# A two-layer transformer block on eight cores: four staging buffers instead of two in three weight loads, and eight buffer clears moved to an earlier place

## The chip, the cores and the metric

The kernel runs on all 8 cores of one Trainium2 chip. The batch has 8 sequences, and each core computes one of them, with no exchange between cores. The time is the device time, in microseconds (us), of the slowest core; lower is better.

## The reference

Input `x` is (8, 4096, 1024) in f32. Two layers are computed, each of which adds an attention and a second block to a residual stream, from the same normalised input. Cut to what matters:

```python
xn = layernorm(x)                                   # layer 0
q  = rms_norm((xn @ Wq) per head of 64)             # 16 heads
kv = xn @ Wkv                                       # 1024 -> 128
k  = rms_norm((kv @ Wk) per head of 32);  v = (kv @ Wv) per head of 32
p  = softmax(causal(q[..., :32] @ k.T / 8))
a0 = pad(p @ v, 32 zeros per head) @ Wo             # attention of layer 0
f0 = xn + second_block(xn)   # layernorm, q/k/v of nested widths, full attention, 8 heads of 128
x1 = x + a0 + f0
xn1 = layernorm(x1)                                 # layer 1
q, k, v = xn1 @ w_q, xn1 @ w_k, xn1 @ w_v           # 16 query heads, 4 key/value heads, rotary
a1 = softmax(q @ k.T / 8) @ v @ w_o                 # full attention, T = 4096
f1 = sigmoid(xr @ W_r) * (relu(xk @ W_k)**2 @ W_v)  # xr, xk: mixes of xn1 with its shift by one token
out = x1 + a1 + f1
```

## The kernel before

One class (`Bld`, from L28) collects the instructions of every engine in a list in program order; each engine then runs its own list, and waits on counting semaphores. Three things in it set the order of the work around the change:

- Every operation of DVE (VectorE), ACT (ScalarE) and POOL (GpSimd) waits for the one before it on the same engine and raises that engine's count. `b.cnt["ve"]` is, at the moment that a line of Python runs, the count that DVE reaches after everything given to it so far.
- `b.ld` issues a load on SP's queue (SyncE), `b.st` a store on POOL's. SP works strictly in order: while one load waits for its semaphore, all later loads stand behind it.
- `b.scope()` opens a memory scope; closing it (`close()`) emits a barrier at which all five engines wait for one another and for all loads and stores.

The stages run one after another, and barriers part them. Layer 0's attention is `emit_l0a`: q projection (from L325), `kvT` (L397), then the scope `esK` for K and V, here called the K pass (from L409 to L500), then the scope `esA` with the attention proper (from L506), then the scope `esO` with the output projection (from L609). `emit_l0ffn` computes the second block of layer 0, whose attention has 64 windows (8 heads by 8 query windows of 512). `emit_assembly_ln` adds up and normalises. `emit_l1a` is layer 1's attention: scope `esP` (from L1182) with the q, k and v projections and the rotary turn, scope `esA` with the attention (64 windows), scope `esO` (from L1444) with the output projection. `emit_l1ffn_final` is the last block.

A weight matrix comes in through `_cast_load` (L234): it is loaded in chunks of 128 rows as f32 into a staging buffer (issue at L244) and cast to bf16 into its own place by DVE (L248). A 1024x1024 matrix has 8 chunks of 512 KB; the two 1024x256 matrices of layer 1 have 8 chunks of 128 KB each. There are two staging buffers, used in turn. The load of a chunk waits for the cast that last read its buffer:

```python
castc = [b.cnt["ve"]] * len(stages)      # at the start: everything given to DVE so far
...
    waits=[("ve", castc[sb_])], slot=slots[sb_])
```

The first matmul behind such a load waits for DVE's count after all its casts, so no matmul starts while chunks are still outstanding. The last block has a loader of its own, `wload` (L1516 to L1531), that does the same work with four staging buffers for three 1024x1024 matrices, 24 chunks in one run.

`aoTs` (L508) are eight bf16 buffers of 128x4096 that hold the transposed attention output of layer 0. Only 64 of the 128 partitions of each are written later, so all are cleared by DVE (L509) at the start of `esA`. Behind the clears stand, on SP's queue, the load of `Epair` (L518), which waits for DVE's count at that point, and the four causal masks (L523); a DVE `nop` (L526) waits for these loads, and the first window's work on DVE follows.

Of the kernel before, what the change touches and what calls it, by code (L numbers as in the profile page):

```python
# [9 lines left out]
F32 = mybir.dt.float32  # L10
BF16 = mybir.dt.bfloat16
# [4 lines left out]
T = 4096  # L16
# [215 lines left out]


def _cast_load(b, es, name, dram_ap, rows, cols, stage, slot=6, scale=None,  # L234
               stage2=None, slot2=7):
    n = rows // 128
    out = b.sb(name + "_b", [128, n * cols], BF16, es)
    stages = [stage, stage2] if stage2 is not None else [stage]
    slots = [slot, slot2] if stage2 is not None else [slot]
    castc = [b.cnt["ve"]] * len(stages)  # L240
    for c in range(n):
        sb_ = c % len(stages)
        stg = stages[sb_]
        ld = b.ld(lambda e, c=c, stg=stg: e.dma_start(  # L244
            out=stg[:, 0:cols], in_=dram_ap[128 * c:128 * c + 128, :]),
            waits=[("ve", castc[sb_])], slot=slots[sb_])
        if scale is None:
            castc[sb_] = b.ve(lambda e, c=c, stg=stg: e.tensor_copy(  # L248
                out[:, cols * c:cols * c + cols], stg[:, 0:cols]),
                waits=[ld], inc="ve")  # L250
        else:
            castc[sb_] = b.ve(lambda e, c=c, stg=stg: e.tensor_scalar(
                out[:, cols * c:cols * c + cols], stg[:, 0:cols], scale, None,
                OP.mult),
                waits=[ld], inc="ve")
    return out
# [35 lines left out]
def emit_l0a(b, consts, caps, xnT, es_xnT, a0_dram, nrm_dram, dbg=None):  # L292
# [4 lines left out]
    es_main = b.scope()  # L297
# [15 lines left out]
    stage = b.sb("l0a_stage", [128, 512], F32, esQ)  # L313
    stageB = b.sb("l0a_stageB", [128, 512], F32, esQ)
# [10 lines left out]
    ptx_evac = [b.cnt["ve"], b.cnt["ve"]]  # L325
    for half in range(2):
        wq_b = _cast_load(b, esQ, f"l0a_wq{half}",
                          caps["wq"][:, 512 * half:512 * half + 512], 1024, 512, stage,
                          stage2=stageB)
        pq_free = [b.cnt["ve"], b.cnt["ve"]]  # L330
        ars = {}
        for tl in range(NT + 1):
# [24 lines left out]
            if tl >= 1:  # L357
# [17 lines left out]
                for jj in range(2):  # L375
                    for a in range(4):
# [12 lines left out]
                    waits=[("pe", tp)])  # L389

    wkv_b = _cast_load(b, esQ, "l0a_wkv", caps["wkv"], 1024, 128, stage,
                       stage2=stageB)
    ve_prev = b.cnt["ve"]
# [11 lines left out]
                       waits=[("pe", pe_kv)], inc="ve")  # L405
    esQ.close()
    es_xnT.close()

    esK = b.scope()  # L409
    stage2 = b.sb("l0a_stage2", [128, 512], F32, esK)  # L410
    wk_b = _cast_load(b, esK, "l0a_wk", caps["wk"], 128, 512, stage2)
    wv_b = _cast_load(b, esK, "l0a_wv", caps["wv"], 128, 512, stage2)
    qg = b.sb("l0a_qg", [1, 64], F32, esK)
# [90 lines left out]
        return  # L504

    esA = b.scope()  # L506
    aoTs = [b.sb(f"l0a_aoT{s}", [128, T], BF16, es_main, side="right") for s in range(8)]
    for s in range(8):  # L508
        b.ve(lambda e, s=s: e.memset(aoTs[s][:], 0.0))  # L509
    PS = b.ps("l0a_PS", [128, 2048], F32, esA)  # L510
    PAV = [b.ps(f"l0a_PAV{p}", [128, 512], F32, esA) for p in range(2)]
    PB2 = b.ps("l0a_PB2", [128, 512], F32, esA)
# [20 lines left out]
    for j in range(4):  # L533
        for w in range(NW):
            for p in range(2):
# [23 lines left out]
                for kt in range(ktn):  # L559
# [27 lines left out]
                    if pending is not None:  # L587
# [19 lines left out]
    es_qkv.close()  # L607

    esO = b.scope()  # L609
    stage3 = b.sb("l0a_stage3", [128, 1024], F32, esO)  # L610
    stage3B = b.sb("l0a_stage3B", [128, 1024], F32, esO)
    wo_b = _cast_load(b, esO, "l0a_wo", caps["wosel"], 1024, 1024, stage3,
                      stage2=stage3B)
    PO = b.ps("l0a_PO", [128, 1024], F32, esO)
    PTf = [b.ps(f"l0a_PTf{i}", [128, 128], F32, esO) for i in range(2)]
    of32 = [b.sb(f"l0a_of32_{i}", [128, 512], F32, esO) for i in range(2)]
# [554 lines left out]
def emit_l1a(b, consts, caps, xnT1, qT1f, a1_dram, nrm_dram):  # L1171
    es_main = b.scope()
# [7 lines left out]
    b.ve(lambda e: e.memset(Kn[:], 0.0))  # L1180

    esP = b.scope()  # L1182
    stage = b.sb("l1_stage", [128, 1024], F32, esP)
    stageB = b.sb("l1_stageB", [128, 1024], F32, esP)
    cos4 = b.sb("l1_cos4", [128, T], F32, esP)
    sin4 = b.sb("l1_sin4", [128, T], F32, esP)
    lc = b.ld(lambda e: e.dma_start(out=cos4[:], in_=caps["cos4"][:]), slot=0)
    ls = b.ld(lambda e: e.dma_start(out=sin4[:], in_=caps["sin4"][:]), slot=1)
    wq1_b = _cast_load(b, esP, "l1_wq", caps["wq1"], 1024, 1024, stage,
                       stage2=stageB)  # L1190
    wk1_b = _cast_load(b, esP, "l1_wk", caps["wk1"], 1024, 256, stage,
                       stage2=stageB)
    wv1_b = _cast_load(b, esP, "l1_wv", caps["wv1"], 1024, 256, stage,
                       stage2=stageB)
    P1m = []
    P2m = []
    for v in range(2):
# [164 lines left out]
    for idx, (jp, v, w) in enumerate(wins):  # L1362
# [61 lines left out]
        for ii in range(2):  # L1424
# [17 lines left out]
    es_kv.close()  # L1442

    esO = b.scope()  # L1444
    stage3 = b.sb("l1_stage3", [128, 1024], F32, esO)
    stage3B = b.sb("l1_stage3B", [128, 1024], F32, esO)
    wo1_b = _cast_load(b, esO, "l1_wo", caps["wo1"], 1024, 1024, stage3,
                       stage2=stage3B)
    PO = b.ps("l1_PO", [128, 1024], F32, esO)
    PTf = [b.ps(f"l1_PTf{i}", [128, 128], F32, esO) for i in range(2)]  # L1450
    of32 = [b.sb(f"l1_of32_{i}", [128, 512], F32, esO) for i in range(2)]
# [276 lines left out]
def build_program():  # L1728
# [45 lines left out]
    with b.ctx:  # L1774
# [23 lines left out]
        if upto.startswith("B") or upto >= "C":  # L1798
            emit_l0a(b, consts, caps, xnT, es_xnT, a0_dram, nrm_dram)
        else:  # L1800
            es_xnT.close()
# [12 lines left out]
        if upto >= "F" and not upto.startswith("B"):  # L1814
            emit_l1a(b, consts, caps, xnT1, qT1f, a1_dram, nrm_dram)
# [85 lines left out]
```

How the kernel before makes its waits and increments, by code:

```python
        def run(e):  # L65
            for sh, v in w:
                e.wait_ge(sh, v)
            r = fn(e)
            if incsem is not None:
                r.then_inc(incsem, n)
# [36 lines left out]
                def run(en):  # L107
                    for sname, v in waits:
                        self.maxwait[sname] = max(self.maxwait[sname], v)
                        en.wait_ge(self.sem[sname], v)
```

## Time and profile before

| | us |
|---|---|
| median of 2 runs | 15308.09 |
| the two runs | 15295.56 and 15320.61 |
| the profiled execution: its own time | 15289.7 |
| its span on the slowest core (core 4) | 15288.1 |
| spans of the 8 cores | 15237.7 to 15288.1 |

The profiled execution is another one beside these two, seen on the slowest of its cores; its own time is 1.6 us over its span. All rows below are from it, and their times count from the span's start. In a timeline row the bracket gives how long the engine had been idle before the instruction, and behind the arrow what ended the idle time. SPq stands for SP's issue of a transfer. The granted clock is that of TensorE, as a share of 2.4 GHz: 0.50 is its level of 1.2 GHz, 1.00 its level of 2.4 GHz.

### The profile page before, as it was taken

How to read it: one execution, taken by the hardware profiler on the slowest of the kernel's cores; microseconds unless marked ns; L12 is line 12 of the kernel's file. 1: busy time of each engine (PE TensorE's matmuls, PEld its weight loads, DVE VectorE, ACT ScalarE, POOL GpSimd, SP SyncE). 2: the span in 40 equal slices, each digit the busy share in tenths (PEclk: the TensorE clock that was granted, in tenths of full speed). 3: DMA queues.
4: the chain of work that ended last, by engine and by line, in shares of the span. 5: the costliest groups of instructions: out<-in, count | busy, mean ns of one | idle time of the engine just before them, and what ended most of it. 6: DMA issues, size and time to landing. Idle time of an engine off the chain costs nothing.

```text
span 15288.1 us, 129772 instructions; the slowest of 8 cores (15237.7 to 15288.1 us)
## 1 busy us (share of the span) xinstructions
PE 10185.3 (67%) x32166; PEld 2799.6 (18%) x32166; DVE 4261.5 (28%) x6881; ACT 4759.5 (31%) x4360; POOL 242.8 (2%) x456
## 2 busy tenths in 40 slices
PE   2322777778625588888731446888888888887566
PEld 1100222222210022222210112212121212122222
DVE  5456222221254421111135332111111111112354
ACT  0001555555000034444400001555554555552000
POOL 0000000000000000000010000000000000000000
PEclk8555555555656688888855555555555555555677
DMA  1000000000111100000044000000000000000111
GB/s 50 6 3 3 1 1 1 1 1 1 44 55 40 37 15 11 11 14 11 10 144 145 10 10 3 2 3 2 3 2 3 2 3 2 3 2 28 66 66 61
DMA packets 113302, 335.26 MB, mean 22 GB/s; under 512 B 17082, under 2 KB 37115, under 8 KB 111358
## 3 DMA queue, kind: packets, MB, share of 16 engines
q1 hardware_dynamic: 74752, 201.59, 4.2%
q0 software_dynamic: 37888, 125.37, 2.2%
q8 instruction: 352, 5.77, 0.2%
q14 instruction: 310, 2.54, 0.1%
HBM read 201.56 MB, written 125.34 MB: 21 GB/s over the span
## 4 chain that ended last, share of the span: by engine, by line
PE 62%; DVE 23%; issue 7%; DMA 4%; ACT 2%; DVEq 1%; SPq 0%; ACTq 0%; POOL 0%; PEldq 0%; POOLq 0%
PE l_PS L1402 9%; PE l_PAV L1377 7%; PE l_PSM L1386 7%; PE l0a_PAV L548 5%; PE l0a_PS L567 5%; PE l0f_PS L966 4%; PE l0f_PSM L948 4%; PE l0f_PAV L937 3%; DVE l0a_recip L599 1%; DVE l_recip L1434 1%; DVE l0f_rrow L992 1%; PE l0a_PQ L338 1%; PE l_PO L1461 1%; PE l0a_PO L628 1%; PE g_PV L1635 1%
## 5 line engine op out<-in xcount | busy, mean ns | idle before, releaser
L1411 ACT ACTIVATE l_PT<-l_PS,l_cb 128x1024 bf16<-128x1024 f32 x2048 | 2280.7, 1114 | 2185.8 <-PE l_PS L1402 2179.9
L1402 PE MATMUL l_PS<-l_qw,l_kT 64*128 64x512 bf16 x4096 | 1638.0, 593 | 6.4 <-DMA l_qw<-qT1f 6.4
L573 ACT ACTIVATE l0a_PTexp<-l0a_PS,l0a_cb 128x1024 bf16<-128x1024 f32 x1152 | 1282.4, 1113 | 1154.5 <-PE l0a_PS L567 1148.6
L1377 PE MATMUL l_PAV<-l_PT,l_V 128*64 128x512 bf16 x4096 | 1310.7, 634 | 415.2 <-DVE l_PAV L1366 390.4
L975 ACT ACTIVATE l0f_PT<-l0f_PS,l0f_cb 128x1536 bf16<-128x1536 f32 (+1 forms) x704 | 1057.3, 1502 | 1146.0 <-PE l0f_PS L966 1139.9
L548 PE MATMUL l0a_PAV<-l0a_PTexp,l0a_V 128*33 128x512 bf16 x2304 | 856.8, 587 | 538.7 <-DVE l0a_PAV L537 298.7
L1386 PE MATMUL l_PSM<-l_PT,cs_onescol_bf 128*1 128x512 bf16 x4096 | 1209.0, 586 | 0.0
L1421 DVE COPY l_pavc<-l_PAV 128x512 f32<-128x512 f32 x64 | 44.3, 692 | 3705.6 <-PE l_PSM L1386 3705.6
L567 PE MATMUL l0a_PS<-l0a_qT_all,l0a_kT_all 32*128 32x512 bf16 x2304 | 914.4, 593 | 2.1 <-POOLq L98 2.1
L966 PE MATMUL l0f_PS<-l0f_qw,l0f_kTh 128*128 128x512 bf16 x2048 | 665.3, 446 | 7.8 <-DMA l0f_kTh<-kT0f 7.8
L937 PE MATMUL l0f_PAV<-l0f_PT,l0f_V 128*128 128x512 bf16 x2048 | 600.6, 403 | 48.6 <-ACT l0f_PT L975 48.0
L1402 PEld LDWEIGHTS l_PS<-l_qw,l_kT 64*128 64x128 bf16 x4096 | 413.0, 101 | 1159.3 <-issue 968.7
L582 DVE TENSOR_TENSOR l0a_PTexp<-l0a_PTexp,cs_mask 128x1024 bf16<-128x1024 bf16 x256 | 177.3, 693 | 1533.0 <-ACT l0a_PTexp L573 1530.5
L948 PE MATMUL l0f_PSM<-l0f_PT,cs_onescol_bf 128*1 128x512 bf16 x2048 | 591.5, 398 | 0.0
L1377 PEld LDWEIGHTS l_PAV<-l_PT,l_V 128*64 128x64 bf16 x4096 | 274.0, 128 | 1322.5 <-issue 1322.5
L988 DVE COPY l0f_pavc<-l0f_PAV 128x512 f32<-128x512 f32 x64 | 44.3, 692 | 1643.4 <-PE l0f_PSM L948 1607.7
L548 PEld LDWEIGHTS l0a_PAV<-l0a_PTexp,l0a_V 128*33 128x33 bf16 x2304 | 239.6, 104 | 1146.5 <-issue 1091.8
L279 ACT ACTIVATE nrm_mq_l1a<-nrm_mq_l1a 1x1 f32<-1x1 f32 x1 | 0.2, 202 | 1197.1 <-DVE nrm_mq_l1a L277 1197.1
L993 PE MATMUL l0f_PAV<-l0f_rrow,cs_onesrow_f 1*128 1x512 f32 x128 | 130.6, 1121 | 347.4 <-DVE l0f_rrow L992 347.4
L567 PEld LDWEIGHTS l0a_PS<-l0a_qT_all,l0a_kT_all 32*128 32x128 bf16 x2304 | 229.0, 99 | 681.9 <-issue 581.1
L1386 PEld LDWEIGHTS l_PSM<-l_PT,cs_onescol_bf 128*1 128x1 bf16 x4096 | 168.6, 79 | 896.4 <-issue 896.4
L380 PE MATMUL l0a_PTx<-cs_ident,l0a_qtb 128*32 128x128 bf16 x512 | 26.3, 293 | 435.2 <-DVE l0a_qm L370 435.2
(287 smaller groups left out, 8879.7 us busy)
## 6 DMA issues: line engine op xcount, KB each, us to landing
ln_x_x<-x SPq DMA_DIRECT2D x32, 512.0 KB, 3.4
a<-l0a_obuf POOLq DMA_DIRECT2D x32, 512.0 KB, 4.4
x<-x SPq DMA_DIRECT2D x32, 512.0 KB, 3.2
f<-l0f_zbuf POOLq DMA_DIRECT2D x32, 512.0 KB, 26.5
as_x<-x SPq DMA_DIRECT2D x32, 512.0 KB, 3.8
as_a<-a SPq DMA_DIRECT2D x32, 512.0 KB, 5.1
as_f<-f SPq DMA_DIRECT2D x32, 512.0 KB
x<-as_x1f POOLq DMA_DIRECT2D x32, 512.0 KB, 6.6
```

Source lines behind the costliest of these rows:

```text
L548: e.matmul(PAV[p][64 * ai:64 * ai + 33, :], V[:, 528 * kt + 33 * h:528 * kt + 33 * h + 33], PT[:, 1024 * bb + 512 * ai:1024 * bb + 512 * a ...
L567: e.matmul(PS[:, 1024 * bb + 512 * ai:1024 * bb + 512 * ai + 512], kTs[j][32 * a:32 * a + 32, 128 * kt:128 * kt + 128], qTs[j][32 * a:32 * ...
L573: exp_t = b.act(lambda e, bb=bb: e.activation(PT[:, 1024 * bb:1024 * bb + 1024], PS[:, 1024 * bb:1024 * bb + 1024], AF.Exp, bias=cb[:], sc ...
L582: mk = b.ve(lambda e, d=d, bb=bb: e.tensor_tensor(PT[:, 1024 * bb:1024 * bb + 1024], PT[:, 1024 * bb:1024 * bb + 1024], masks2[d][:], OP.m ...
L937: e.matmul(PAV[:], V0[:, 1024 * kt + 128 * h:1024 * kt + 128 * h + 128], PT[:, 1536 * bb + 512 * i:1536 * bb + 512 * i + 512], start=(kt = ...
L948: e.matmul(PSM[0:1, :], consts["onescol_bf"][:], PT[:, 1536 * bb + 512 * i:1536 * bb + 512 * i + 512], start=(kt == 0), stop=(lastg and i ...
L966: e.matmul(PS[:, 1536 * bb + 512 * i:1536 * bb + 512 * i + 512], kTh[hb][:, 128 * kt:128 * kt + 128], qwin[qb_][:], start=True, stop=True),
L975: exp_t = b.act(lambda e, bb=bb, gn=gn: e.activation(PT[:, 1536 * bb:1536 * bb + 512 * gn], PS[:, 1536 * bb:1536 * bb + 512 * gn], AF.Exp, ...
L1377: b.pe(lambda e, kt=kt, g=g, ii=ii, bb=bb, last=last: e.matmul(PAV[64 * ii:64 * ii + 64, :], V1[:, 256 * kt + 64 * g:256 * kt + 64 * g + 6 ...
L1386: r_ = b.pe(lambda e, kt=kt, g=g, ii=ii, bb=bb, last=last: e.matmul(PSMn[32 * g:32 * g + 1, :], consts["onescol_bf"][:], PT[:, 1024 * bb + ...
L1402: pe_s = b.pe(lambda e, kt=kt, v=v, ii=ii, bb=bb, qb_=qb_: e.matmul(PS[:, 1024 * bb + 512 * ii:1024 * bb + 512 * ii + 512], kT64[v][64 * i ...
L1411: exp_t = b.act(lambda e, bb=bb: e.activation(PT[:, 1024 * bb:1024 * bb + 1024], PS[:, 1024 * bb:1024 * bb + 1024], AF.Exp, bias=cb[:], sc ...
```

## The change

`_cast_load` takes lists of staging buffers and of semaphores. Three loads use four staging buffers, with four semaphores, in place of two: `wo` of layer 0, the three projection matrices of layer 1 (which share the buffers), and `wo` of layer 1. The other calls of `_cast_load` (`wq`, `wkv`, `wk`, `wv` of layer 0, and the four matrices of the second block) stay as they are. Beside that, the `aoTs` buffers and their eight clears move from the start of `esA` to a place ahead of the K pass.

```diff
 def _cast_load(b, es, name, dram_ap, rows, cols, stage, slot=6, scale=None,
-               stage2=None, slot2=7):
+               stage2=None, slot2=7, stages=None, slots=None):
...
-    stages = [stage, stage2] if stage2 is not None else [stage]
-    slots = [slot, slot2] if stage2 is not None else [slot]
+    if stages is None:
+        stages = [stage, stage2] if stage2 is not None else [stage]
+        slots = [slot, slot2] if stage2 is not None else [slot]
...
@@ emit_l0a
     esQ.close()
     es_xnT.close()
+    aoTs = [b.sb(f"l0a_aoT{s}", [128, T], BF16, es_main, side="right")
+            for s in range(8)]
+    for s in range(8):
+        b.ve(lambda e, s=s: e.memset(aoTs[s][:], 0.0))
 
     esK = b.scope()
...
     esA = b.scope()
-    aoTs = [b.sb(f"l0a_aoT{s}", [128, T], BF16, es_main, side="right") for s in range(8)]
-    for s in range(8):
-        b.ve(lambda e, s=s: e.memset(aoTs[s][:], 0.0))
...
-    stage3 = b.sb("l0a_stage3", [128, 1024], F32, esO)
-    stage3B = b.sb("l0a_stage3B", [128, 1024], F32, esO)
-    wo_b = _cast_load(b, esO, "l0a_wo", caps["wosel"], 1024, 1024, stage3,
-                      stage2=stage3B)
+    stg3 = [b.sb(f"l0a_stage3{i}", [128, 1024], F32, esO) for i in range(4)]
+    wo_b = _cast_load(b, esO, "l0a_wo", caps["wosel"], 1024, 1024, None,
+                      stages=stg3, slots=[4, 5, 6, 7])
@@ emit_l1a
-    stage = b.sb("l1_stage", [128, 1024], F32, esP)
-    stageB = b.sb("l1_stageB", [128, 1024], F32, esP)
+    stg1 = [b.sb(f"l1_stage{i}", [128, 1024], F32, esP) for i in range(4)]
...
-    wq1_b = _cast_load(b, esP, "l1_wq", caps["wq1"], 1024, 1024, stage,
-                       stage2=stageB)
+    wq1_b = _cast_load(b, esP, "l1_wq", caps["wq1"], 1024, 1024, None,
+                       stages=stg1, slots=[4, 5, 6, 7])
... (wk1 and wv1, 1024x256, in the same way; then, in esO:)
-    wo1_b = _cast_load(b, esO, "l1_wo", caps["wo1"], 1024, 1024, stage3,
-                       stage2=stage3B)
+    wo1_b = _cast_load(b, esO, "l1_wo", caps["wo1"], 1024, 1024, None,
+                       stages=stgF, slots=[4, 5, 6, 7])
```

## Rows read from the trace of the kernel before

**Rows 1.** The page: its head line, and the chain that ended last by engine.
```profile
span 15288.1 us, 129772 instructions; the slowest of 8 cores (15237.7 to 15288.1 us)
PE 62%; DVE 23%; issue 7%; DMA 4%; ACT 2%; DVEq 1%; SPq 0%; ACTq 0%; POOL 0%; PEldq 0%; POOLq 0%
```

**Rows 2.** Windows: stretch, PE, PEld, DVE, ACT, POOL busy, granted clock, DMA share, GB/s.
```profile
5433.00:7625.00 2192.00, 1801.73 (x6263) 510.63 (x6264) 383.96 (x315) 1055.92 (x704) 33.99 (x63) 0.84 0.03 11
9490.00:13924.00 4434.00, 3848.34 (x12330) 881.16 (x12328) 532.74 (x568) 2264.59 (x2034) 0.00 (x0) 0.50 0.01 2
3821.00:3845.00 24.00, 0.18 (x1) 0.13 (x2) 5.88 (x9) 0.00 (x0) 0.00 (x0) 0.50 0.51 175
8310.00:8322.00 12.00, 0.01 (x1) 0.04 (x2) 2.64 (x9) 0.00 (x0) 0.00 (x0) 0.50 0.32 88
14423.00:14468.00 45.00, 0.00 (x0) 0.00 (x0) 16.91 (x25) 0.00 (x0) 0.00 (x0) 0.50 0.84 280
```

**Rows 3.** Timeline, K pass and attention of layer 0: start, duration, operation [idle before].
```profile
951.01 0.33 SPq L244 DMA_DIRECT2D l0a_stage<-wk  x1
...
1376.90 3.47 DVE L509 MEMSET l0a_aoT<- 128x4096 bf16 x1 [2.25 <-issue]
...
1377.39 2.32 ACT L573 ACTIVATE l0a_PTexp<-l0a_PS,l0a_cb 128x1024 bf16<-128x1024 f32 x2 [4.20 <-PE l0a_PS L567]
...
1408.12 3.47 DVE L509 MEMSET l0a_aoT<- 128x4096 bf16 x1 [0.99 <-DVE l0a_aoT L509]
...
1411.68 0.35 SPq L518 DMA_DIRECT2D cs_Epair<-c_Epair  x1
...
1419.63 0.48 DVE L537 MEMSET l0a_PAV<- 128x512 f32 x1 [8.04 <-DVEq L526]
```

**Rows 4.** Timeline, the two output projections' weight loads: first issue, first cast, last cast.
```profile
3823.99 0.33 SPq L244 DMA_DIRECT2D l0a_stage<-wosel  x1
...
3828.00 0.69 DVE L248 CAST l0a_wo_b<-l0a_stage 128x1024 bf16<-128x1024 f32 x1 [6.68 <-DMA l0a_stage<-wosel]
...
3843.98 0.69 DVE L248 CAST l0a_wo_b<-l0a_stage3B 128x1024 bf16<-128x1024 f32 x1 [1.31 <-DMA l0a_stage3B<-wosel]
...
13936.90 0.33 SPq L244 DMA_DIRECT2D l_stage<-wo  x1
...
13941.03 0.69 DVE L248 CAST l_wo_b<-l_stage 128x1024 bf16<-128x1024 f32 x1 [6.79 <-DMA l_stage<-wo]
...
13959.28 0.69 DVE L248 CAST l_wo_b<-l_stage3B 128x1024 bf16<-128x1024 f32 x1 [1.83 <-DMA l_stage3B<-wo]
```

**Rows 5.** Timeline, the last stage's weight load through four staging buffers.
```profile
14423.08 0.83 SPq L1523 DMA_DIRECT2D g_x<-wrT  x2
...
14428.00 0.69 DVE L1527 CAST g_wr_b<-g_x 128x1024 bf16<-128x1024 f32 x1 [16.33 <-DMA g_x<-wrT]
...
14433.56 0.69 DVE L1527 CAST g_wr_b<-g_a 128x1024 bf16<-128x1024 f32 x1 [0.58 <-DMA g_a<-wrT]
...
14440.76 0.69 DVE L1527 CAST g_wr_b<-g_a 128x1024 bf16<-128x1024 f32 x1 [1.76 <-DMA g_a<-wrT]
...
14466.65 0.69 DVE L1530 TENSOR_SCALAR g_wv_b<-g_a 128x1024 bf16<-128x1024 f32 x1 [0.55 <-DMA g_a<-wvT]
```

**Rows 6.** Timeline, layer 1's projection weights through two staging buffers.
```profile
8280.73 0.69 DVE L248 CAST l_wq_b<-l_stage 128x1024 bf16<-128x1024 f32 x1 [15.23 <-DMA l_stage<-wq]
...
8298.51 0.69 DVE L248 CAST l_wq_b<-l_stageB 128x1024 bf16<-128x1024 f32 x1 [2.43 <-DMA l_stageB<-wq]
...
8299.28 0.33 SPq L244 DMA_DIRECT2D l_stage<-wk  x1
...
8299.70 0.39 SPq L244 DMA_DIRECT2D l_stageB<-wk  x1
...
8321.55 0.29 DVE L248 CAST l_wv_b<-l_stageB 128x256 bf16<-128x256 f32 x1 [0.44 <-DMA l_stageB<-wv]
...
8321.99 3.57 PE L1223 MATMUL l_PL<-xnT_all,l_wq_b 128*128 128x512 bf16 x8 [59.03 <-DVE l_wv_b L248]
```

More of the change, by code:

```diff
@@ L1188, in emit_l1a @@
     ls = b.ld(lambda e: e.dma_start(out=sin4[:], in_=caps["sin4"][:]), slot=1)
-    wq1_b = _cast_load(b, esP, "l1_wq", caps["wq1"], 1024, 1024, stage,
-                       stage2=stageB)
[L1191 to L1194, printed above, removed]
+    wq1_b = _cast_load(b, esP, "l1_wq", caps["wq1"], 1024, 1024, None,
+                       stages=stg1, slots=[4, 5, 6, 7])
+    wk1_b = _cast_load(b, esP, "l1_wk", caps["wk1"], 1024, 256, None,
+                       stages=stg1, slots=[4, 5, 6, 7])
+    wv1_b = _cast_load(b, esP, "l1_wv", caps["wv1"], 1024, 256, None,
+                       stages=stg1, slots=[4, 5, 6, 7])
     P1m = []
@@ L1444, in emit_l1a @@
     esO = b.scope()
-    stage3 = b.sb("l1_stage3", [128, 1024], F32, esO)
-    stage3B = b.sb("l1_stage3B", [128, 1024], F32, esO)
-    wo1_b = _cast_load(b, esO, "l1_wo", caps["wo1"], 1024, 1024, stage3,
-                       stage2=stage3B)
+    stgF = [b.sb(f"l1_stage3{i}", [128, 1024], F32, esO) for i in range(4)]
+    wo1_b = _cast_load(b, esO, "l1_wo", caps["wo1"], 1024, 1024, None,
+                       stages=stgF, slots=[4, 5, 6, 7])
     PO = b.ps("l1_PO", [128, 1024], F32, esO)
```

## The prediction

> **What bounds the kernel now.** I read the page first: its head line and the chain that ended last. TensorE holds 62% of that chain, VectorE 23%, transfers 4% [rows 1]. Then I read windows by stage. The three long attentions are most of the span; two of them stand here, the second block's of layer 0 with PE busy 1801.73 of 2192 us and layer 1's with 3848.34 of 4434 us, and each moves next to nothing (DMA share 0.03 and 0.01) [rows 2]. The change touches no instruction inside them. So what it can win lies in the 4% of transfers, of which it touches three blocks, and the question is how long those are. Last I read the timeline at the five places of the diff. At the weight loads the reader should see that nothing covers them: while `wo` of layer 0 comes in, PE works 0.18 of 24 us [rows 2], and the first projection of layer 1 has idled 59.03 us when its last cast releases it [rows 6]. A microsecond saved there is a microsecond of span, one for one. But these are 21, 41 and 23 us in 15,288.
>
> **Part 1, `wo` of layer 0.** Today SP issues the first chunk at 3823.99, the first cast starts at 3828.00 and the last ends at 3843.98 + 0.69 = 3844.67: 20.68 us [rows 4]. With two buffers a third load leaves only after the first cast. The trace holds the same work with four buffers: the last stage's load, with the same chunk size and casts of the same 0.69 us. There 24 casts start from 14428.00 to 14466.65, so 38.65 / 23 = 1.68 us apart, and the first starts 14428.00 - 14423.08 = 4.92 us after the first issue [rows 5]. Carried over: 4.92 + 7 x 1.68 + 0.69 = 17.4 us, a gain of **3.3 us**. The lower end is that stage's own first eight chunks, slower than its mean: 14440.76 + 0.69 - 14423.08 = 18.4 us, a gain of 2.3. The upper end is set by DVE: where the data are already there, one cast follows another after 0.58 idle plus 0.69 work = 1.27 us [rows 5]; with today's first wait of 4.01 us that is 4.01 + 7 x 1.27 + 0.69 = 13.6 us, a gain of 7.1. I take the middle value, since it is the mean over the longest stretch of this very pattern. Four buffers do not halve the time, because the transfers are already near what the engines carry: their share is 0.51 with two buffers and 0.84 with four [rows 2].
>
> The Trainium skill ("DMA: Bandwidth & Descriptors", section Bandwidth) puts what a core gets from HBM at about 358 GB/s, where this trace shows 280 GB/s over the four-buffer load [rows 2]. By the page a chunk of 524,288 bytes would take 1.46 us instead of 1.68, and the three blocks of large chunks together would gain 3 x 7 x 0.22 = 4.6 us more than I sum here; the measured rate is what I use.
>
> **Part 2, `wo` of layer 1.** The same block takes 13959.28 + 0.69 - 13936.90 = 23.07 us today [rows 4]. Against 17.4 us that is a gain of **5.7 us**, and with the same two ends 4.7 and 9.5.
>
> **Part 3, `wq1`.** Its first chunk stands on SP's queue behind two tables of 2 MB, and two more chunks behind it do not make it earlier: I leave the first cast at 8280.73. Today seven steps lead from there to 8298.51, 17.78 us [rows 6]. At 1.68 us they take 11.8, a gain of **6.0**. Ends: 12.76 us as in the first eight chunks of [rows 5], a gain of 5.0; and 7 x 1.27 = 8.9, a gain of 8.9.
>
> **Part 4, `wk1` and `wv1`.** No row shows small chunks through four buffers. Today 16 chunks take 8321.55 + 0.29 - 8299.28 = 22.56 us, in 8 rounds of two, so 2.82 us a round [rows 6]. Four buffers make 4 rounds of four. A round then holds two more issues, 8299.70 - 8299.28 = 0.42 us apart [rows 6]: 2.82 + 0.84 = 3.66 us, four of them 14.6 us, a gain of **7.9**. From below: if bytes set the pace, each round takes twice as long and nothing is won. From above: rounds as long as today, a gain of 11.3. I stay near the upper end because the transfer share is only 0.32 here [rows 2], so rounds are mostly waiting. Between the three matrices of layer 1 the queue still drains, since each starts by waiting for all casts of the one before.
>
> **Part 5, the moved clears.** The first starts at 1376.90 and the eighth ends at 1408.12 + 3.47 = 1411.59: 34.7 us. Almost nothing else runs: two exponentials are done by 1377.39 + 2.32 = 1379.71, and the first window waits until 1419.63 for masks whose queue head, the `Epair` load, leaves at 1411.68, right when the last clear is done [rows 3]. Without the clears that load leaves when the barrier opens, about 1376.9, so the window starts 34.7 us earlier, and the two exponentials lie beside the mask loads, which take 1419.63 - 1411.68 = 8 us. That is a gain of 34.7. In the new place the clears stand behind a barrier on DVE. Behind them on DVE come the casts of `wk` and `wv` and the whole K pass; on SP the `wk` load, which today leaves at 951.01 [rows 3], starts by waiting for `b.cnt["ve"]`, now with the eight clears in it, and the `wv`, `qg` and `kg` loads stand behind it. On POOL nothing is due before the end of the K pass. So that load leaves 34.7 us later and everything follows: a loss of 34.7. The sum is **0**. The clears could only be hidden if the load left before them, and its wait excludes that; a loss without the gain is a rival below.
>
> **The sum.** 3.3 + 5.7 + 6.0 + 7.9 + 0 = 22.9 us; lower ends 2.3 + 4.7 + 5.0 + 0 = 12.0, upper ends 7.1 + 9.5 + 8.9 + 11.3 = 36.8. Against its own execution: 15289.7 - 22.9 = 15266.8 us. That execution is 18.4 us under the median of the two runs, 15308.1, which is the number compared: 15308.1 - 22.9 = **15285.2 us**, or 0.15% less.
>
> **The rivals.**
> - *The deeper queue wins nothing.* If four transfers in flight only share what two already take, the rounds stretch and casts come no sooner. For it: share 0.51 rises to only 0.84 between two and four buffers [rows 2]. Against it: casts 1.68 us apart there, but 15.98 / 7 = 2.28 in `wo` of layer 0 today [rows 4, 5]. Time 15308, no change. Chance 0.10.
> - *Slower: the clears cost in the new place and are not given back.* The place is the start of layer 0's attention. If something other than the clears held the `Epair` load until 1411.7, the K pass would start 34.7 us later for nothing: 15308.1 + 34.7 - 22.9 = 15319.9 us. It decides as soon as less than 22.9 of those 34.7 us come back. Against it: the load leaves 0.09 us after the last clear ends [rows 3]. Chance 0.05.
> - *Slower by far: the clock of the second block's attention falls.* It runs at a granted 0.84, layer 1's at 0.50, the level of 1.2 GHz [rows 2]. If an earlier start made it settle at 0.50, its 1801.73 us of PE work would become 1801.73 x 0.84 / 0.50 = 3027, about 1225 us more: 16,510. Against it: nothing in the diff changes that stage or the one ahead of it. Chance 0.02.
> - *Faster by far: the clock of layer 1's attention rises* to the 0.84 of the other: 3848.34 x (1 - 0.50 / 0.84) = 1558 us less, 13,727 us. The Trainium skill ("TensorE: Matmul & The Clock Gate", part 1) says that work releases the engine from 1.2 to 2.4 GHz; this trace does not agree, for PE is busy 87% of that stage and stays at 0.50 through 4434 us [rows 2]. A few microseconds earlier will not change it. Chance 0.01.
>
> **How the numbers follow.** The forecast, gains of 12 to 37 us with neutral clears, has 0.82. The measurement can tell a change of about 2%, 306 us, from none; the forecast and the first two rivals lie far inside that, 0.82 + 0.10 + 0.05 = 0.97, and the clock cases give 0.02 slower and 0.01 faster. For the range I take the two executions at the edges: 15289.7 - 36.8 = 15253 and 15320.6 - 12.0 = 15309, and widen each by 12.5, half the distance of the two runs, since the same program moves by that much: 15240 to 15321. It holds the first two rivals too.
>
> **What would show it.** In the changed trace: first issue to last cast of `wo` about 17.4 us in both layers, casts of `wq1` 1.68 us apart, the 16 small chunks in about 14.6 us, in fours; the `wk` load of layer 0 leaving near 986 instead of 951, and the first window's work starting at about the same time as before, near 1419. The attentions must be as long as before. The prediction is wrong if a load block is no shorter, if the start of layer 0's attention is later, or if an attention's granted clock differs.

## The result, and the profile after

The changed kernel takes 15,261.7 us (median of 31 runs, 15,242.8 to 15,311.9), the kernel before 15,295.1 us beside it (median of 30). The ratio is 0.9980, with a 95% interval of 0.9973 to 0.9987: about 31 us less, between 20 and 41. That is 0.2%, far inside the 2% that counts as no change, and inside the range of the forecast.

The page of the changed kernel, its head line and the chain that ended last by engine. They answer to [rows 1]; the slowest core is now core 1, and the execution's own time is 15,267.9 us.

```profile
span 15266.4 us, 129772 instructions; the slowest of 8 cores (15229.2 to 15266.4 us)
...
PE 62%; DVE 23%; issue 7%; DMA 4%; ACT 2%; DVEq 1%; SPq 0%; ACTq 0%; POOL 0%; PEldq 0%; POOLq 0%
```

The number of instructions and the chain are what they were. The page can't show where 31 us went; the stretches of the trace can. First the windows of the changed kernel, with the columns of [rows 2]: the second block's attention, layer 1's attention, the `wo` load of layer 0, and the 16 small chunks of layer 1.

```profile
5433.00:7600.00 2167.00, 1777.16 (x6170) 503.47 (x6170) 384.01 (x315) 1040.12 (x693) 34.00 (x63) 0.84 0.03 11
9480.00:13890.00 4410.00, 3825.10 (x12285) 875.57 (x12284) 532.47 (x567) 2257.08 (x2027) 0.00 (x0) 0.50 0.01 2
3818.00:3834.00 16.00, 0.00 (x0) 0.00 (x0) 5.18 (x8) 0.00 (x0) 0.00 (x0) 0.50 0.78 262
8289.00:8305.00 16.00, 0.00 (x0) 0.00 (x0) 4.72 (x17) 0.00 (x0) 0.00 (x0) 0.50 0.49 132
```

The attentions keep their clocks, 0.84 and 0.50. The third window holds all 4 MB of `wo`, the wait for the first chunk included, so its 262 GB/s against the 175 of two buffers say no more than that the same bytes came in 16 us instead of 24. The window of the small chunks holds nearly all of their load too: 132 GB/s at a share of 0.49, where a stretch inside the load had 88 at 0.32.

What the buffers change shows in shorter windows. First two neighbouring slices of the `wo` load of layer 0 with two buffers (the kernel before, core 4), then 12 us in the middle of that load with four (the changed kernel, core 1):

```profile
3826.00:3828.00 2.00, 0.00 (x0) 0.00 (x0) 0.00 (x0) 0.00 (x0) 0.00 (x0) 0.50 0.98 385
3828.00:3830.00 2.00, 0.00 (x0) 0.00 (x0) 1.39 (x2) 0.00 (x0) 0.00 (x0) 0.50 0.17 68
```

```profile
3821.00:3833.00 12.00, 0.00 (x0) 0.00 (x0) 4.86 (x7) 0.00 (x0) 0.00 (x0) 0.50 0.89 303
```

With two buffers the transfers' share falls from 0.98 to 0.17 between one pair of chunks and the next. With four it stays at 0.89 on the mean over 12 us.

The timeline of the changed kernel at the two output projections (it answers to [rows 4]): the first issue, the first and the last cast, the first matmul.

```profile
3818.11 8.61 SPq L245 DMA_DIRECT2D l0a_stage<-wosel  x8
3821.91 0.69 DVE L249 CAST l0a_wo_b<-l0a_stage 128x1024 bf16<-128x1024 f32 x1 [6.46 <-DMA l0a_stage<-wosel]
...
3833.67 0.69 DVE L249 CAST l0a_wo_b<-l0a_stage 128x1024 bf16<-128x1024 f32 x1 [1.14 <-DMA l0a_stage<-wosel]
...
3834.51 3.57 PE L629 MATMUL l0a_PO<-l0a_aoT,l0a_wo_b 128*128 128x512 bf16 x8 [25.30 <-DVE l0a_wo_b L249]
...
13911.08 10.47 SPq L245 DMA_DIRECT2D l_stage<-wo  x8
13915.31 0.69 DVE L249 CAST l_wo_b<-l_stage 128x1024 bf16<-128x1024 f32 x1 [6.89 <-DMA l_stage<-wo]
...
13926.90 0.69 DVE L249 CAST l_wo_b<-l_stage 128x1024 bf16<-128x1024 f32 x1 [0.54 <-DMA l_stage<-wo]
```

The casts start (3833.67 - 3821.91) / 7 = 1.68 us apart in layer 0 and (13926.90 - 13915.31) / 7 = 1.66 in layer 1 (a mean over seven steps: they come in groups, not evenly), and the first matmul follows the last cast at once: PE still waits for the load, but for less of it.

The timeline of the changed kernel at layer 1's projections (for [rows 6]), from the issue of the first of the two tables that stand ahead of the weights:

```profile
8261.40 0.33 SPq L1187 DMA_DIRECT2D l_cos<-c_cos  x1
...
8276.68 0.69 DVE L249 CAST l_wq_b<-l_stage 128x1024 bf16<-128x1024 f32 x1 [14.43 <-DMA l_stage<-wq]
...
8288.34 0.69 DVE L249 CAST l_wq_b<-l_stage 128x1024 bf16<-128x1024 f32 x1 [1.16 <-DMA l_stage<-wq]
8289.10 5.65 SPq L245 DMA_DIRECT2D l_stage<-wk  x8
...
8304.61 0.29 DVE L249 CAST l_wv_b<-l_stage 128x256 bf16<-128x256 f32 x1 [0.42 <-DMA l_stage<-wv]
...
8305.05 3.57 PE L1223 MATMUL l_PL<-xnT_all,l_wq_b 128*128 128x512 bf16 x8 [45.36 <-DVE l_wv_b L249]
```

The casts of `wq1` are (8288.34 - 8276.68) / 7 = 1.67 us apart, the 16 small chunks take 8304.61 + 0.29 - 8289.10 = 15.8 us, and PE waits 45.36 us where it waited 59.03.

Last the timeline of the changed kernel at the clears' new place and at the first window of layer 0's attention (for [rows 3]), with the last `kvT` cast ahead of it:

```profile
944.56 0.69 DVE L404 CAST l0a_kvT<-l0a_PQ 128x512 bf16<-128x512 f32 x1 [2.21 <-PEq L98]
949.13 3.47 DVE L412 MEMSET l0a_aoT<- 128x4096 bf16 x1 [3.88 <-issue]
...
980.35 3.47 DVE L412 MEMSET l0a_aoT<- 128x4096 bf16 x1 [0.99 <-DVE l0a_aoT L412]
983.90 0.33 SPq L245 DMA_DIRECT2D l0a_stage<-wk  x1
986.63 0.43 DVE L249 CAST l0a_wk_b<-l0a_stage 128x512 bf16<-128x512 f32 x1 [2.81 <-DMA l0a_stage<-wk]
989.96 0.43 DVE L249 CAST l0a_wv_b<-l0a_stage 128x512 bf16<-128x512 f32 x1 [2.90 <-DMA l0a_stage<-wv]
...
1408.44 0.35 SPq L520 DMA_DIRECT2D cs_Epair<-c_Epair  x1
...
1409.91 2.32 ACT L575 ACTIVATE l0a_PTexp<-l0a_PS,l0a_cb 128x1024 bf16<-128x1024 f32 x2 [4.20 <-PE l0a_PS L569]
...
1416.75 0.48 DVE L539 MEMSET l0a_PAV<- 128x512 f32 x1 [9.59 <-DVEq L528]
```

The `wk` load leaves 0.08 us after the last clear ends (980.35 + 3.47 = 983.82). At the other end the `Epair` load, the head of the mask loads' queue, leaves at 1408.44, and the two exponentials lie beside these loads. The same cast in the kernel before, on core 4:

```profile
947.66 0.69 DVE L403 CAST l0a_kvT<-l0a_PQ 128x512 bf16<-128x512 f32 x1 [2.21 <-PEq L98]
```

Counted from the end of that cast, the `wk` load left after 951.01 - 948.35 = 2.66 us before and leaves after 983.90 - 945.25 = 38.65 us now, 36.0 later. The first window starts after 1419.63 - 948.35 = 471.3 and 1416.75 - 945.25 = 471.5 us.

One core of one execution is little to go by, so the same stretches were read on all eight cores of each profile. Medians, in us:

| stretch | before | after | difference |
|---|---|---|---|
| `wo` of layer 0: first issue to first matmul | 22.0 | 16.2 | -5.8 |
| layer 1: issue of the tables to first projection | 57.9 | 43.9 | -14.0 |
| `wo` of layer 1: first issue to first matmul | 22.4 | 16.3 | -6.1 |
| last `kvT` cast to first window of layer 0's attention | 471.2 | 471.6 | +0.4 |
| sum | | | -25.5 |

The medians of the attentions differ by 1.1 us at most (2402.2 and 2402.2, 2189.6 and 2190.7, 4464.6 and 4464.6); single cores lie further off, in the second block's attention by up to 18 us (cores 4 and 5 before, 0 and 1 after). The sum of 25.5 lies inside the measured 20 to 41 us.

### The profile page after: what moved, and what is told of

It is laid out like the page before. It is cut to its first block, busy times and chain, and to the rows that moved or that the text cites. A ratio compares the mean times of both kernels' runs of the same rounds, so it can differ in the third digit from the quotient of the medians.

```text
span 15266.4 us, 129772 instructions; the slowest of 8 cores (15229.2 to 15266.4 us)
## 1 busy us (share of the span) xinstructions
PE 10197.4 (67%) x32166; PEld 2800.5 (18%) x32166; DVE 4259.9 (28%) x6881; ACT 4762.6 (31%) x4360; POOL 242.9 (2%) x456
## 4 chain that ended last, share of the span: by engine, by line
PE 62%; DVE 23%; issue 7%; DMA 4%; ACT 2%; DVEq 1%; SPq 0%; ACTq 0%; POOL 0%; PEldq 0%; POOLq 0%
PE l_PS L1402 9%; PE l_PAV L1377 7%; PE l_PSM L1386 7%; PE l0a_PAV L550 5%; PE l0a_PS L569 5%; PE l0f_PSM L949 4%; PE l0f_PS L967 4%; PE l0f_PAV L938 3%; DVE l0a_recip L601 1%; DVE l_recip L1434 1%; DVE l0f_rrow L993 1%; PE l0a_PQ L339 1%; PE l_PO L1460 1%; PE l0a_PO L629 1%; PE g_PV L1634 1%
## 5 line engine op out<-in xcount | busy, mean ns | idle before, releaser
L381 PE MATMUL l0a_PTx<-cs_ident,l0a_qtb 128*32 128x128 bf16 x512 | 26.3, 293 | 434.8 <-DVE l0a_qm L371 434.8
## 6 DMA issues: line engine op xcount, KB each, us to landing
f<-l0f_zbuf POOLq DMA_DIRECT2D x32, 512.0 KB, 26.3
```

## Experiments

The theory under test: the deeper buffering gives all of the gain, because the casts then follow the transfers at the transfers' own pace, and the moved clears are neutral because both places lie on the path. Rivals: the gain is the clears' (less idle DVE at a better place), or four buffers are not yet the transfers' pace and more would give more.

**Each part alone.** The first kernel has the deeper loads of the change, with the clears back at their old place; the second is the kernel before with only the clears moved.

```diff
(deeper loads alone, against the changed kernel)
@@ emit_l0a, behind es_xnT.close()
-    for s in range(8):
-        b.ve(lambda e, s=s: e.memset(aoTs[s][:], 0.0))
@@ emit_l0a, behind esA = b.scope()
+    for s in range(8):
+        b.ve(lambda e, s=s: e.memset(aoTs[s][:], 0.0))
(clears alone: the same move the other way, in the kernel before)
```

> The changed kernel with the eight clears back at their old place: only the four staging buffers are left of the change. Theory (the loads win, the clears are neutral): the three load blocks as in the changed kernel, medians over the cores 16.2, 43.9 and 16.3 us instead of 22.0, 57.9 and 22.4, and from the end of kvT to the first window of layer 0's attention 471 to 472 us, with the Epair load leaving after the clears again; the time is that of the changed kernel, about 15262 us, 25 to 31 below before. Rival (moving the clears is part of the gain or eats part of it): the time differs from the changed kernel by tens of us, and the stretch between kvT and the first window by as much.

> The kernel before with only the eight clears moved ahead of the K pass; all loads keep two buffers. Theory: neutral, the first window of layer 0's attention starts 471 to 472 us after the end of kvT as before, and the time is that of the kernel before, about 15295 us. Rival (the clears cost 34.7 us at the new place and are not given back at the old one): that stretch is 506 us and the time about 15330 us. Rival (the clears are hidden at the new place): 437 us and about 15260 us.

Deeper loads alone: ratio 0.9982 (0.9968 to 0.9995), 27 us less; the three load stretches are 16.1, 43.3 and 15.9 us, the fourth stays at 470.9. Together the three load stretches are 27.0 us shorter than before. Clears alone: ratio 0.9995 (0.9982 to 1.0007), no difference that can be measured; the fourth stretch is 471.1 us, and the load stretches stay near those of before (22.0, 55.7, 22.0). The 55.7 against 57.9 is the same code, so a median of layer 1's stretch is good to some 2 us only: in this kernel the first cast behind the tables came 14.1 us after their issue, before 15.8. So the gain is the loads', and the move of the clears gives and costs nothing that these runs can tell.

**More and fewer buffers.** Eight buffers for `wo` of layer 0, so that all eight chunks are in flight at once, and a single one for `wo` of layer 1.

```diff
-    stg3 = [b.sb(f"l0a_stage3{i}", [128, 1024], F32, esO) for i in range(4)]
+    stg3 = [b.sb(f"l0a_stage3{i}", [128, 1024], F32, esO) for i in range(8)]
...
-                      stages=stg3, slots=[4, 5, 6, 7])
+                      stages=stg3, slots=[0, 1, 2, 3, 4, 5, 6, 7])
...
-    stgF = [b.sb(f"l1_stage3{i}", [128, 1024], F32, esO) for i in range(4)]
+    stgF = [b.sb(f"l1_stage3{i}", [128, 1024], F32, esO) for i in range(1)]
...
-                       stages=stgF, slots=[4, 5, 6, 7])
+                       stages=stgF, slots=[4])
```

> The changed kernel with eight staging buffers for wo of layer 0, so that no load there waits for a cast, and with one buffer for wo of layer 1. Theory A (with four buffers the transfers themselves set the pace): first issue to first matmul of wo of layer 0 stays near the 16.2 us of four buffers, within 1.5 us. Theory B (with four buffers the wait for a cast still sets it): it falls to about 14 us, the 13.6 us that one cast each 1.27 us would take. For the single buffer both expect a full trip for every chunk, 8 x (3.7 + 0.69 + 0.1) = 36 us from issue to the last cast, against 22.4 with two and 16.3 with four.

The windows of this kernel over the load with eight buffers:

```profile
3818.00:3834.00 16.00, 0.00 (x0) 0.00 (x0) 5.13 (x8) 0.00 (x0) 0.00 (x0) 0.50 0.85 262
3821.00:3833.00 12.00, 0.00 (x0) 0.00 (x0) 4.69 (x7) 0.00 (x0) 0.00 (x0) 0.50 0.99 305
```

Its timeline, eight buffers first and the single one behind:

```profile
3817.96 4.67 SPq L245 DMA_DIRECT2D l0a_stage<-wosel  x8
3822.47 0.69 DVE L249 CAST l0a_wo_b<-l0a_stage 128x1024 bf16<-128x1024 f32 x1 [7.17 <-DMA l0a_stage<-wosel]
...
3833.73 0.69 DVE L249 CAST l0a_wo_b<-l0a_stage 128x1024 bf16<-128x1024 f32 x1 [0.56 <-DMA l0a_stage<-wosel]
...
13891.18 0.69 DVE L249 CAST l_wo_b<-l_stage 128x1024 bf16<-128x1024 f32 x1 [6.25 <-DMA l_stage<-wo]
...
13919.81 0.69 DVE L249 CAST l_wo_b<-l_stage 128x1024 bf16<-128x1024 f32 x1 [3.47 <-DMA l_stage<-wo]
```

All eight issues leave within 4.67 us, yet the casts still come (3833.73 - 3822.47) / 7 = 1.61 us apart, on the median core 1.65 where four buffers have 1.64. In the middle of the load the transfers' share is now 0.99, and still only 305 GB/s are moved, where four buffers had 0.89 and 303. From issue to first matmul it is 17.1 us on the median core (15.0 to 17.8), no better than the 16.2 of four buffers: theory A. One buffer puts (13919.81 - 13891.18) / 7 = 4.09 us between casts, 33.5 us to the first matmul, a little under the 36 expected. So one, two, four and eight buffers make 33.5, 22, 16 and 17 us: four already reach the transfers' pace. What sets that pace with all eight cores loading stays open. The execution, 15,282.9 us, carries the long load of layer 1 in it.

**The clears on POOL.** The same eight clears at the new place, issued on POOL's queue, where nothing is due before the end of the K pass.

```diff
-        b.ve(lambda e, s=s: e.memset(aoTs[s][:], 0.0))
+        b.gp(lambda e, s=s: e.memset(aoTs[s][:], 0.0))
```

> The changed kernel with the eight clears given to POOL in place of DVE, at the same new place. POOL has nothing to do through the K pass, and the wait of the wk load on DVE's count then holds no clear. Theory (the clears sit on the path only because DVE and the wk load wait for them): the stretch from the end of kvT to the first window falls by the 34.7 us of the clears, from 471.6 to about 437, and the time from 15262 to about 15227 us. Rival (POOL's clears slow DVE's own work beside them, or are so slow that the barrier behind the K pass waits for them): the stretch shrinks by much less than 34.7 us, and single DVE instructions of the K pass take longer than before (0.69 us for the 128x512 ones).

The timeline of this kernel behind the last `kvT` cast:

```profile
948.59 29.12 POOL L412 MEMSET l0a_aoT<- 128x4096 bf16 x8 [947.89 <-issue]
951.15 1.23 DVE L249 CAST l0a_wk_b<-l0a_stage 128x512 bf16<-128x512 f32 x1 [5.43 <-DMA l0a_stage<-wk]
...
956.21 0.18 DVE L424 TENSOR_TENSOR l0a_g<-l0a_qg,l0a_kg 1x32 f32<-1x32 f32 x1
956.50 3.09 DVE L426 TENSOR_SCALAR l0a_g<-l0a_g 1x32 f32<-1x32 f32 x1
959.69 20.77 DVE L428 COPY l0a_g<-l0a_g 1x32 f32<-1x32 f32 x15
```

The copies and the clears by line (counts, shortest/median/longest in ns, first and last start):

```profile
L428 DVE COPY l0a_g<-l0a_g x15: 169/170/3527, 959.7 to 980.3; 1x32 f32<-1x32 f32 x15
L412 POOL MEMSET l0a_aoT<- x8: 3512/3512/3610, 948.6 to 974.2; 128x4096 bf16 x8
```

The ratio is 0.9971 (0.9955 to 0.9987) and the fourth stretch 456.0 us: only 15.6 of the 34.7 us come back. The theory's 437 us was missed, and its first rival came true. The `wk` load does leave early, but the few small operations that DVE has to do next run beside the clears and take far longer. The row of 15 copies, 20.77 us where the changed kernel has 3.98, is not 15 slow copies: on every core the first five, beside the last five clears, take 3.53 us each, as long as a clear, and the ten behind the last clear 0.17 as ever. With the operation of 3.09 instead of 0.17 and two casts of 1.23 and 0.92 instead of 0.43, the slowed operations cost 5 x 3.36 + 2.92 + 0.80 + 0.49 = 21.0 us. That is the whole of what is missing against the clears on ACT below, 456.0 - 434.9 = 21.1 us.

**The loads ahead of the clears.** The clears stay on DVE, but the loads of `wk`, `wv`, `qg` and `kg` are issued first, with a buffer of its own for `wv`. It tells whether the delayed load is what the clears cost, or their own time on DVE.

```diff
+    stage2b = b.sb("l0a_stage2b", [128, 512], F32, esK)
...
+    lwk = b.ld(lambda e: e.dma_start(out=stage2[:], in_=caps["wk"][:]), slot=6)
+    lwv = b.ld(lambda e: e.dma_start(out=stage2b[:], in_=caps["wv"][:]), slot=7)
     ldg = b.ld(lambda e: e.dma_start(out=qg[:], in_=caps["qgv"][:]), slot=5)
     ldk = b.ld(lambda e: e.dma_start(out=kg[:], in_=caps["kgv"][:]), slot=4)
+    for s in range(8):
+        b.ve(lambda e, s=s: e.memset(aoTs[s][:], 0.0))
+    b.ve(lambda e: e.tensor_copy(wk_b[:], stage2[:]), waits=[lwk])
+    b.ve(lambda e: e.tensor_copy(wv_b[:], stage2b[:]), waits=[lwv])
```

> The changed kernel with the loads of wk, wv, qg and kg of the K pass issued ahead of the eight clears, so that their waits hold no clear, and with a buffer of its own for wv; the clears stay on DVE at the new place, ahead of the two casts. Theory (at the new place nothing hides beside the clears only because the wk load waits for them): the loads leave at the barrier, land beside the clears, and the two waits of 2.8 and 2.9 us in front of the casts vanish; the stretch from the end of kvT to the first window falls from 471.6 to about 466 us. Rival (something else holds the loads): 471 to 472 us.

Its timeline:

```profile
945.02 0.33 SPq L421 DMA_DIRECT2D l0a_stage<-wk  x1
...
946.28 3.47 DVE L426 MEMSET l0a_aoT<- 128x4096 bf16 x1 [3.88 <-issue]
...
977.50 3.47 DVE L426 MEMSET l0a_aoT<- 128x4096 bf16 x1 [0.99 <-DVE l0a_aoT L426]
981.08 0.43 DVE L427 CAST l0a_wk_b<-l0a_stage 128x512 bf16<-128x512 f32 x1
981.61 0.43 DVE L428 CAST l0a_wv_b<-l0a_stage2b 128x512 bf16<-128x512 f32 x1
```

The two casts no longer wait at all, where they waited 2.81 and 2.90 us, and the stretch is 465.7 us, 5.9 less than in the changed kernel. So of 34.7 us only the two loads' waits were to be hidden in this way; the rest is DVE's own time, ahead of casts that nothing can pass.

**The clears on ACT, inside the K pass.** In the K pass ACT waits for DVE in every round. Eight of its rounds take one clear each, as a copy of `kvT` times zero (`kvT` is finite).

```diff
-    for s in range(8):
-        b.ve(lambda e, s=s: e.memset(aoTs[s][:], 0.0))
...
                 rinvks[nb][:], lnsk[:], AF.Exp, bias=0.0, scale=-0.5), inc="act")
+            if 2 <= tl < 10:
+                b.act(lambda e, s=tl - 2: e.activation(
+                    aoTs[s][:], kvT[:], AF.Copy, bias=0.0, scale=0.0))
```

> The changed kernel with the eight clears given to ACT, one in each of eight tiles of the K pass, as a copy of kvT times zero. ACT idles about 11 us in each tile there, and DVE and the wk load no longer wait for a clear. Theory (the clears cost only because DVE carries them; POOL's clears gave back 15 of 34.7 us because DVE's work beside them was slowed, not because the place is wrong): the stretch falls by the whole 34.7 us, from 471.6 to about 437, and DVE's instructions in the K pass keep their lengths; time about 15227 us. Rival (any other engine's clears slow DVE's beside them): the stretch stays above 450 us, with longer DVE instructions. Rival (ACT's clears come between a tile's sums and its scale factors): no DVE instruction is longer, but DVE waits for ACT in the eight tiles, some us each.

The timeline of this kernel, two rounds of the K pass:

```profile
978.97 5.45 DVE L477 TENSOR_SCALAR l0a_ktmp<-l0a_kf,l0a_rinvk 128x32 f32<-128x32 f32 x16
...
980.00 3.62 ACT L472 ACTIVATE l0a_aoT<-l0a_kvT 128x4096 bf16<-128x4096 bf16 x1
...
991.30 0.31 ACT L466 ACTIVATE l0a_lnsk<-l0a_msk,fc 128x16 f32<-128x16 f32 x1 [7.69 <-DVE l0a_msk L463]
```

A clear takes ACT 3.62 us, and ACT still waits 7.69 us for DVE behind it. The stretch is 434.9 us, 36.7 less than in the changed kernel: the whole of the clears' 34.7 us, and 1.2 more because the `wk` load leaves 2.66 us behind the last `kvT` cast, where the first clear started only 3.88 us behind it; 0.8 us has no row. DVE's operations keep their lengths. The ratio to before is 0.9967 (0.9953 to 0.9980), about 50 us less.

**And four buffers everywhere.** The other weight loads of layer 0 get four buffers as well: `wq` in two halves, `wkv`, and `qw`, `kw`, `vw`, `ow` of the second block.

```diff
-                          caps["wq"][:, 512 * half:512 * half + 512], 1024, 512, stage,
-                          stage2=stageB)
+                          caps["wq"][:, 512 * half:512 * half + 512], 1024, 512, None,
+                          stages=stg0, slots=[4, 5, 6, 7])
... (wkv, qw and kw, vw, ow in the same way)
```

> The kernel of the clears on ACT, with four staging buffers also for the loads that the change left at two: wq (two halves) and wkv of layer 0, and the four matrices of the second block. Theory (a block with eight large chunks gets 6 us shorter by four buffers wherever it is): the four blocks of the second block 4 x 6 = 24 us, the two halves of wq, for which PE waits 51 us together, by the same ratio 16.2 / 22.0 to 38, 13 us, wkv 4 us: together 41 us, so about 15186 us, 0.7% below before. Rival (those loads are covered, or their rate is limited otherwise): the blocks stay as long and the time is that of the clears on ACT.

How the casts of `qw` lie, a view of the load helper's line by tile (counts, shortest/median/longest in ns, first and last start). First the changed kernel, two buffers:

```profile
L249 DVE CAST l0f_qw_b<-l0f_stage_q x4: 693/694/694, 4590.7 to 4605.5; 128x1024 bf16<-128x1024 f32 x4
L249 DVE CAST l0f_qw_b<-l0f_stageB_q x4: 694/694/694, 4592.0 to 4608.8; 128x1024 bf16<-128x1024 f32 x4
```

The same view of this kernel, four buffers:

```profile
L249 DVE CAST l0f_qw_b<-l0f_stage_q x8: 693/694/695, 4541.6 to 4552.4; 128x1024 bf16<-128x1024 f32 x8
```

Eight casts start over 18.1 us with two buffers and over 10.8 with four. From first issue to the end of the last cast the four loads of the second block fall from 21.7, 22.1, 22.1 and 22.6 us with the clears on ACT alone to 14.8, 15.3, 15.6 and 16.4 (medians over the cores), 26.3 in all. From first issue to first matmul the two halves of `wq` fall from 15.5 and 15.4 to 11.3 and 10.8 us, and `wkv` from 10.1 to 6.3, 12.5 in all. Together that is 38.8 us. The kernel takes 15,186.6 us, ratio 0.9941 (0.9924 to 0.9958), about 90 us less than before: the best version of this study. That its time is the expected 15,186 to the microsecond is luck: the second block gave 26.3 us for the 24 expected, `wq` and `wkv` 12.5 for 17. The stretches would make 25.5 + 36.7 + 38.8 = 101 us, inside the measured 64 to 116.

## Why the prediction was right, step by step

- **What bounds it, and the size.** Right. Nothing in the attentions moved, and what moved are the three load blocks that nothing covers. All are some 20 to 60 us long, so the result could only be a few tenths of a per cent.
- **Part 1, `wo` of layer 0: mis-sized.** The term was 3.3 us and measured 5.8, still between its ends (2.3 and 7.1). The spacing held: 1.68 us on core 1, to the hundredth by luck, for the eight cores have 1.42 to 1.69 with a median of 1.64. Two other pieces of the term were off. The block of before was read on core 4 alone, the core of the page, and its block was the shortest of the eight: 20.8 us from issue to first matmul, where the median is 22.0. And the first cast comes 4.26 us after the first issue on the median core (3.47 to 5.64; 3.80 on core 1), not the 4.92 carried over from [rows 5]. These make 1.2 and 0.7 of the 2.5 us missing, the spacing 0.3; the last 0.3 have no row.
- **Part 2, `wo` of layer 1.** 5.7 forecast, 6.1 measured, partly by luck: core 4's block of before was 0.8 us longer than the median (23.2 to the first matmul, against 22.4), and the block after came out at 16.3 instead of 17.4. The two errors work against each other.
- **Parts 3 and 4, layer 1's projections.** 6.0 + 7.9 = 13.9 forecast, 14.0 measured for the whole stretch. On core 1 the casts of `wq1` took the 11.7 us that were forecast as 11.8, on the median core 11.0, a gain of 6.3 for the 6.0. The 16 small chunks took 15.8 us on core 1 and 15.1 on the median core instead of 14.6, a gain of 7.6 for the 7.9. The size came out far nearer than either bound, but the picture of four whole rounds did not: on core 1 each matrix waits once, 2.59 and 2.38 us for its first chunk, and then 1.25 at most from one cast to the next, because every load leaves as soon as its own buffer is free.
- **The bandwidth.** The Trainium skill ("DMA: Bandwidth & Descriptors", section Bandwidth) has some 358 GB/s for a core, by which a chunk would take an estimated 1.46 us. With four buffers the chunks came 1.66 to 1.68 us apart on core 1 and with eight 1.61 on core 6, at 303 and 305 GB/s in the middle of the load. So these loads stay below the Trainium skill's figure on the mean, with eight buffers even at a share of 0.99, though a slice of 2 us can lie above it (385 with two buffers). All eight cores load at nearly the same time; no run here loads on one core alone. The 280 GB/s of the prediction is lower than its 1.68 us a chunk, which make 312, because its window holds the wait for the first chunk.
- **Part 5, the clears.** Right in its sum: +0.4 us in the changed kernel, no difference alone, and the places where the load leaves (984, forecast 986) and the first window starts (1417, forecast 1419) are as told. Both halves were some 1.2 us larger than the 34.7 forecast: the first clear starts 3.88 us behind the last `kvT` cast, where the load had left after 2.66, so the load leaves 36.0 us later, and from there to the `Epair` load it is 35.8 us shorter (medians). The prediction made the wait of the load the one obstacle to hiding the clears. That was too narrow: with the load ahead only 5.9 us came back, since DVE itself is what the start of the K pass waits for. The cover was on another engine, in ACT's waits.
- **The rivals.** "The deeper queue wins nothing" fell: 27 us came from the deeper loads alone. "The clears cost and are not given back" fell with the stretch of 471.1 us in the kernel that only moves them. Both clock rivals fell with 0.84 and 0.50 in the windows after.
- **The absolute level.** The forecast lies 23.5 us above the measured median. Of these 13.0 are the level of before, which stood at 15,308.1 by two runs and at 15,295.1 by thirty; the other 10.5 are the gain, 22.9 forecast and 33.4 between the medians. The stretches account for 25.5 of that; the remaining 8 us are within the interval and have no place in the trace. They are less than single cores of one profile differ in the second block's attention.

## What to carry to other kernels

Where a load has nothing beside it, count the time from one cast to the next against the time of one transfer: as long as casts come further apart than the transfers' own pace (2.3 to 2.6 us against 1.6 to 1.7 here), more buffers help, and behind that point they don't (eight were no better than four). Work that is moved from one place on the path to another on the same engine gives nothing; look for an engine that waits in every round, as ACT did in the K pass, and give it one piece a round. And take a stretch from the median of all cores, before it goes into a sum: one core's was off by 1.2 us here, a third of the term. Before a mean is taken from a row that merges many instructions, ask for the shortest and the longest of them: the 15 copies beside the clears on POOL were five of 3.53 us and ten of 0.17.

## What the runs showed of the hardware that was not expected

**Clears on POOL stop VectorE, one operation for each clear.** Of the 15 copies of 1x32 five took 3.53 us, each as long as a clear of 3.51, and the ten that came when the clears were done 0.17. A cast of 128x512 that began inside a clear took 1.23 instead of 0.43 and ended 0.3 us behind that clear (951.15 + 1.23 against 948.59 + 3.51), an operation with a scalar took 3.09 instead of 0.17; the one operation with two inputs kept its 0.18. The Trainium skill ("SBUF — State Buffer", section SBUF: two separate sides) says that the two engines share one pair of ports, held by one of them for a whole instruction, and counts operations with two inputs only against a POOL operation that reads. The trace agrees, in which operations were slowed and in how long: one copy gets through for each clear, on all eight cores. The same clears on ACT slowed nothing that DVE did.

**The last stage's length differs from core to core with its clock.** Two cores of the kernel with the clears on POOL, the last stage by windows from its first matmul to the end, core 0 and core 4:

```profile
14406.00:15243.00 837.00, 581.98 (x1757) 221.88 (x1790) 408.61 (x680) 39.51 (x65) 17.05 (x32) 0.66 0.18 58
```

```profile
14410.00:15210.00 800.00, 542.38 (x1792) 211.44 (x1792) 408.64 (x680) 39.50 (x65) 17.05 (x32) 0.72 0.18 61
```

The same work takes 37 us longer where 0.66 is granted instead of 0.72 (both are means over the stretch), and PE's busy time is 40 us longer. In the profile of before all eight cores lie at 796 to 800 us; in the changed kernel they reach 813, with a median of 804, and with the clears alone moved 804, with a median of 799. This is as large as the whole gain, and the two cores that have it in the kernel with the clears on POOL are its slowest (15,242.9 and 15,241.3 us, the others 15,200.9 to 15,218.3).

The cores that lose clock are neighbours. In the last stage they are cores 0 and 1 with the clears on POOL (837 and 833 us), 6 and 7 in the changed kernel (812 and 813) and with the loads first (821 and 831), and both these pairs with eight buffers and one (819 and 825, 832 and 830). In the second block's attention they are cores 4 and 5 before and 0 and 1 after, at a granted 0.84 where the other six have 0.85. What sets it is not shown.

Nothing on record says that the change makes the low clock likelier. Each run lists every core's mean clock: 31 of the 256 values of the changed kernel lie at 0.593 or lower, 12%, and 13% and 10% of those of the kernel before that ran beside the experiments.
